# Edge attributes and window numbers in PSUM as one operand of the one-hots and selectors

### What is the reference?

```python
h_s = s @ lin1_ws * a * _inv(S_IN)
h_v = jnp.einsum('nci,cd->ndi', v, lin1_wv) * a[:, :, None] * _inv(V_IN)
hid = jax.nn.silu(edge_scalars @ fc_w1 * _inv(R))
w = hid @ fc_w2 * _inv(FC_HID)
w1, w2, w3, w4, w5 = jnp.split(w, [64, 128, 160, 192], axis=-1)
es = h_s[edge_src]
ev = h_v[edge_src]
e0 = edge_attr[:, :1]
e1 = edge_attr[:, 1:4]
m_s1 = w1 * es * e0
m_s2 = w4 * jnp.einsum('eci,ei->ec', ev, e1) * _inv(3)
m_v1 = (w2 * es)[:, :, None] * e1[:, None, :]
m_v2 = w3[:, :, None] * ev * e0[:, :, None]
m_v3 = w5[:, :, None] * jnp.cross(ev, e1[:, None, :]) * _inv(2)
...
agg_s = jax.ops.segment_sum(mid_s, edge_dst, num_segments=n) * inv_nn
agg_v = jax.ops.segment_sum(mid_v, edge_dst, num_segments=n) * inv_nn
...
x = _layernorm(x + ...)
```

### What was edited?

The attributes are no longer loaded whole into SBUF: SyncE loads those of one pass (one pair of units) at a time. PE copies them, by a product with the identity, into PSUM, behind the MLP weights in banks 0 and 2. DVE copies the window's node numbers once into the last 32 columns of the same banks, before PE's projection starts. `point` now reads the node numbers, and `select` the attributes, from PSUM; the other operand of each stays in SBUF, as does the result. `point` waits for the MLP weights of its half. The second `point` moves behind the first `add_sums`; the register steps of `advance` move ahead of the last two products, and those for the attributes' semaphore go.

```diff
-    attr = sb("attr", [P, (pairs + 2) * PAIR_ATTR])
+    attr = sb("attr", [P, PAIR_ATTR])
...
+    BEHIND = 2 * W_COLS
+    attr_ps = [banks[i][:, BEHIND:BEHIND + n * COMP] for i, n in ((0, HALF), (2, SLOTS - HALF))]
+    iota_ps = [banks[i][:, 512 - WINDOW:512] for i in (0, 2)]
...
-            sp.wait_ge(s_attr, 16)
-            sp.dma_start(attr[:, PAIR_ATTR:], attr_d[:, PAIR_ATTR:]).then_inc(s_attr, 16)
...
+                    sp.wait_ge(s_w, it * NG + (4 - NG))
+                    sp.dma_start(attr[:, :], attr_d[:, bass.ds(following * PAIR_ATTR, PAIR_ATTR)]).then_inc(s_attr, 16)
                     for half in range(len(HALVES)):
...
+            dve.wait_ge(s_const, 2)
+            for io in iota_ps:
+                nc.vector.tensor_copy(io, iota[:, :]).then_inc(s_iota_ps, 1)
...
-                io = iota[:, :].rearrange("p (j n) -> p j n", j=1).to_broadcast([P, n, WINDOW])
+                io = iota_ps[half].rearrange("p (j n) -> p j n", j=1).to_broadcast([P, n, WINDOW])
                 dve.wait_ge(s_rel, it + 1)
+                dve.wait_ge(s_w, it * NG + 2 * (half + 1))
                 nc.vector.tensor_tensor(hot, io, r, ALU.is_equal).then_inc(s_onehot, 1)
...
-            def select(it, v, half, attributes):
+            def select(it, v, half):
...
-                dve.wait_ge(s_attr, attributes)
                 dve.wait_ge(s_agg, it * NG + 4 * (half + 1))
-                e = attr[:, bass.ds((v * SLOTS + a) * COMP, n * COMP)].rearrange("p (j k n) -> p j k n", k=COMP, n=1)\
-                    .to_broadcast([P, n, COMP, WINDOW])
+                e = attr_ps[half].rearrange("p (j k n) -> p j k n", k=COMP, n=1).to_broadcast([P, n, COMP, WINDOW])
...
-                    dve.reg_alu(attr_reg, v * 16 + 16, 32, ALU.min)
-                    attributes = dve.snap(attr_reg, min_val=16, max_val=32)
                     point(it, v, 0)
-                    select(it, v, 0, attributes)
+                    select(it, v, 0)
                     multiply(it, 0)
-                    point(it, v, 1)
                     multiply(it, 1)
                     add_sums(it, 0, at_node(0))
+                    point(it, v, 1)
                     multiply(it, 2)
                     move_window(v, 0, j)
-                    select(it, v, 1, attributes)
+                    select(it, v, 1)
...
+                    advance(dve, pair_reg, pass_reg, step_reg, v, j)
                     multiply(it, 6)
                     first_guess(it)
                     multiply(it, 7)
-                    advance(dve, pair_reg, pass_reg, step_reg, v, j)
...
+            pe.wait_ge(s_iota_ps, 2)
             for i in range(node_tiles):
...
                 live = [slots_of(2 * q + ab, last_pair) for ab in (0, 1)]
+                if q < 2:
+                    pe.wait_ge(s_attr, it * 16 + 16)
+                    a = q * HALF * COMP
+                    n = attr_ps[q].shape[1]
+                    nc.tensor.matmul(attr_ps[q], ident[:, :], attr[:, a:a + n], start=True, stop=True)
...
+            pe.wait_ge(s_const, 1)
             mlp_pair(0, 0)
```

More of the change, by code:

```diff
@@ L237, in build @@
     sums_ps = banks[4:6]
+    BEHIND = 2 * W_COLS
+    attr_ps = [banks[i][:, BEHIND:BEHIND + n * COMP] for i, n in ((0, HALF), (2, SLOTS - HALF))]
+    iota_ps = [banks[i][:, 512 - WINDOW:512] for i in (0, 2)]
+    assert BEHIND + HALF * COMP <= 512 - WINDOW
     turned_ps = banks[6]
@@ L290, in build @@
     s_zeroed = sem("accumulators_zeroed")
+    s_iota_ps = sem("window_numbers_in_psum")
     s_sums_zero = sem("unit_sums_zeroed")
@@ L886, in _ @@
                     dve.register("window_b") as window_b, dve.register("vector_pair") as pair_reg, \
-                    dve.register("vector_pass") as pass_reg, dve.register("vector_step") as step_reg, \
-                    dve.register("attributes") as attr_reg:
+                    dve.register("vector_pass") as pass_reg, dve.register("vector_step") as step_reg:
                 windows = (window_a, window_b)
@@ L938, in _ @@
                 point(it, v, 0)
-                select(it, v, 0, 32)
+                select(it, v, 0)
                 multiply(it, 0, True)
-                point(it, v, 1)
                 multiply(it, 1, True)
                 add_sums(it, 0, at_node(0))
+                point(it, v, 1)
                 move_window(v, 0, j)
-                select(it, v, 1, 32)
+                select(it, v, 1)
                 multiply(it, 2, True)
```

### What does the profiler show before the change?

How to read it: one execution, slowest core, us unless ns; L and a number is a source line. 1 busy time by engine, 2 the same in 40 slices (tenths; PEclk the granted TensorE clock), 3 DMA queues, 4 the chain that set the end, 5 groups by cost and what they waited for, 6 DMA issues and landing times.

```text
span 1081.6 us, 36638 instructions
## 1 busy us (share of the span) xinstructions
PE 916.4 (85%) x10536; PEld 605.0 (56%) x10536; DVE 768.6 (71%) x2319; ACT 417.8 (39%) x1195; POOL 800.3 (74%) x827
## 2 busy tenths in 40 slices
PE   8688888888888888888888888888888888889886
PEld 7455555555565555555555555555555555655554
DVE  6576767776777777776777777777767777777775
ACT  5333343434343434343434343434343434343432
POOL 4677777777777777777777777777777777777772
PEclk9899999999999999999999999999999999999998
DMA  9343434343434343333333333434343434343431
GB/s 289 94 108 96 111 96 111 96 110 99 108 99 106 101 104 101 104 106 99 106 101 107 98 107 98 109 98 109 96 110 95 110 96 109 98 110 95 110 95 33
DMA packets 119285, 114.28 MB, mean 106 GB/s; under 512 B 51522, under 2 KB 97804, under 8 KB 119148
## 3 DMA queue, kind: packets, MB, share of 16 engines
q0 software_dynamic: 38688, 66.08, 23.6%
q1 hardware_dynamic: 52140, 31.97, 10.9%
q10 hardware_dynamic: 28448, 16.13, 5.1%
HBM read 107.18 MB, written 6.92 MB: 105 GB/s over the span
## 4 chain that ended last, share of the span: by engine, by line
POOL 43%; issue 39%; DMA 7%; DVE 6%; PE 2%; POOLq 1%; DVEq 1%; SPq 0%; ACT 0%; ACTq 0%
POOL arena L474 43%; DMA arena<-h_table,index 6%; DVE arena L779 3%; DVE arena L770 1%; DMA acc_k<-xb_dram 1%; POOLq L470 1%; PE bank L1115 0%; PE bank L1027 0%; DVEq L898 0%; DVEq L322 0%; PE bank L1029 0%; DMA index<-src_dram 0%; PE bank L1079 0%; POOLq L326 0%; POOLq L481 0%
## 5 line engine op out<-in xcount | busy, mean ns | idle before, releaser
L474 POOL DMA_INDIRECT arena<-h_table,index x806 | 787.3, 977 | 261.2 <-issue 238.5
L1079 PE MATMUL bank<-arena,selector 128*32 128x192 f32 (+2 forms) x6448 | 363.1, 332 | 117.6 <-DVE arena L779 117.6
L1079 PEld LDWEIGHTS bank<-arena,selector 128*32 128x32 f32 x6448 | 235.1, 110 | 180.5 <-DVE arena L779 144.8
L779 DVE TENSOR_TENSOR arena<-bank,arena 128x288 f32<-128x288 f32 x806 | 331.6, 446 | 0.0
L770 DVE TENSOR_TENSOR arena<-bank,arena 128x256 f32<-128x256 f32 x461 | 178.9, 388 | 178.9 <-DMA arena<-h_table,index 173.4
L1053 PE MATMUL bank<-weights,hidden 64*128 64x224 f32 x1614 | 225.6, 392 | 0.0
L1053 PEld LDWEIGHTS bank<-weights,hidden 64*128 64x128 f32 x1614 | 141.4, 193 | 115.9 <-issue 111.0
L809 DVE TENSOR_TENSOR selector<-arena,attr 128x1024 f32<-128x1024 f32 x116 | 126.7, 1092 | 20.3 <-DVE arena L796 12.7
L1040 PE MATMUL bank<-edges,weights 128*128 128x512 f32 x232 | 127.7, 635 | 14.4 <-DMA edges<-edges_dram 10.9
L529 ACT ACTIVATE hidden<-bank 128x512 f32<-128x512 f32 x116 | 63.1, 544 | 149.3 <-PE bank L1040 149.3
L560 ACT ACTIVATE acc_t<-acc_k 128x512 f32 x57 | 35.9, 630 | 202.3 <-DVE acc_c L830 202.3
(11 more groups left out here) (106 smaller groups left out, 502.0 us busy)
## 6 DMA issues: line engine op xcount, KB each, us to landing
edges<-edges_dram SPq DMA_DIRECT2D x58, 256.0 KB
arena<-h_table,index POOLq DMA_INDIRECT x806, 2.6
edges<-edges_dram SPq DMA_DIRECT2D x58, 192.0 KB
rows_in<-rows_dram ACTq DMA_DIRECT2D x57, 80.5 KB
out_dram<-normed ACTq DMA_DIRECT2D x57, 80.0 KB
xa_t<-xa_dram ACTq DMA_DIRECT2D x57, 64.0 KB
index<-src_dram SPq DMA_DIRECT2D x174, 2.0 KB
attr<-attr_dram SPq DMA_DIRECT2D x1, 1652.0 KB, 9.1
```

The source lines that it names most:

```text
L474: pool.indirect_dma_start(out=gathered[:, j, :], out_offset=None, in_=table, in_offset=bass.IndirectOffsetOnAxis(ap=index[g // 2][:, col:c ...
L779: last = nc.vector.tensor_tensor(bass.AP(arena, products_at + (2 * g + k) * PROD, [[ARENA, P], [KIND_STEP, 3], [V_CH, 3], [1, V_CH]]), kin ...
L1079: last = nc.tensor.matmul(sums_ps[ab][c * WINDOW:(c + 1) * WINDOW, to:to + count * length], selector[:, j * P + c * WINDOW:j * P + (c + 1) ...
```

### How fast was the old version?

| | before |
|---|---|
| time, median of 3 runs | 1085.37 us (1083.9 to 1086.09) |
| the profiled execution, its span | 1083.54 us, 1081.6 us |
| busy: PE, POOL, DVE, ACT | 916.4, 800.3, 768.6, 417.8 us |
| chain that ended last: POOL, issue, DMA, DVE | 43%, 39%, 7%, 6% |
| TensorE clock granted, mean | 0.972 |

### What was predicted before the run?

POOL was taken to bound the loop: 806 gathers x (0.977 + 0.30) us is 1029 us of the 1081.6 us span. Shorter gathers were to save 25 us: 1085.4 - 25 is 1060 us, 1054 to 1068 in 8 of 10 cases.

### What happened to the run time?

Slower: a run takes 5.4% more time than it did.

The changed kernel takes 1146.78 us (median of 4 runs, 1137.68 to 1159.02), the kernel before 1085.01 us beside it; the ratio is 1.054, with a 95% interval of 1.047 to 1.061. Slower by 5%, where 1060 us was forecast.

What follows compares the result with a forecast made beforehand.

Steps and rivals of the forecast that it cites:

- the loads of attributes and the moved register steps lie off this path: SyncE's attribute loads and the moved register steps: said to lie off POOL's path of gathers; no time given to them.
- PE's room: PE at 85% busy waits for DVE's products; a pass of 17.5 us was said to have room for 0.45 us more.
- The slower way that was named: PE becomes the pacer, its added work on the path against only part of the gain: about 1095 us; slower 0.06.
- the one-hots' wait: DVE's one-hots now wait for PE's MLP weights; named in the slower way, where PE becomes the pacer.
- the added 26 us: PE's 116 small products with the identity, at 0.22 us each: 26 us in all, on the path if PE paces.
- The gathers' part: POOL's gathers: held near their start by DVE operations with both operands in SBUF; a PSUM operand would free them.
- The gain hoped for: POOL's gathers falling from 977 to 942 ns, x 806: up to 28 us, of which 25 were counted.
- The start: Before the loop: projection waits for node-number copies, but the large attribute load leaves; perhaps 1 us either way.

### Why was the prediction wrong?

**The main cause: the attributes' load was put, with a wait on PE's progress, ahead of the edge loads in SyncE's queue; the edges come late, PE stands still for 1.95 us a pass in the mean, its granted clock falls to half behind the gap in 54 of 56 passes, and PE becomes the pacer.** With that load and its wait moved behind the edge loads, nothing else changed, the kernel took 1053.19 us instead of 1146.78. With the queue left as it was and the gap filled with six products that nothing uses, it took 1053.79 us and the clock was 0.994 instead of 0.885, although the edges' product came no earlier after PE's work before it (2.16 us in the mean, 1.95 in the changed kernel). So nearly all of the 93 us is the halved clock.

The rows give its size. In the timeline of the changed kernel the edges' product of a pass, two instructions, took 2.07 us at the low level and 1.12 at the high one; over 1.5 us it was in 36 of 58 passes, in 2 with the load behind the edges, in none with the gap filled. In 19 more passes of the changed kernel the clock fell later, 1.1 to 1.6 us after that product's start. In all it was at the low level for 265 us, against 23 with the load behind the edges. A pass took 19.24 us in the mean against 17.53; over 56 passes that is 96 us, the whole difference of the two profiled spans (1147.4 and 1051.4 us).

The gap comes back in every pass because the edges are issued on PE's own progress. SyncE waits for PE's MLP weights (56 passes, 85.4 us), spends 0.77 us on the attributes' load and the steps around it, and in the pass followed in the trace the edges land 2.83 us after their issue, while PE has only 1.8 us of other work. That a slower PE brings on the next gap was not shown: with the gap filled SyncE was held by the same wait in 49 passes, and the clock stayed up.

This is the pattern that the Trainium skill describes in TensorE: Matmul & The Clock Gate, section "HAM oscillation — how this bites in real kernels": a wait for a DMA ahead of each tile, after which each tile starts with a slow clock. The trace agrees that such a wait is followed by a low clock, in 54 of 56 passes; the waits that the page describes are longer than the 1.95 us here.

**The step that failed: "the loads of attributes and the moved register steps lie off this path".** The load was put at nothing without a reason, and what stands behind it in the same queue was not asked. It cost 92 us there: with its wait left ahead of the edges and only the load moved behind them, the kernel took 1055.25 us. The profile before gave a warning: PE already waited for edges 41 times, 10.9 us in all, so they landed with nothing to spare, and a delay in front of them could reach PE. That the register steps lie off the path was not tried by itself; they are all in the kernel of 1053.19 us.

**PE's room was reckoned at a clock that was not kept.** The two products with the identity, which copy a pass's attributes to PSUM, were put at 0.22 us each, 0.45 a pass. The row that gave 0.22 us counts single instructions, and a float32 product here is two; in the changed kernel one took 0.33 us from its start to the next product (507.88 to 508.21), so about 0.67 a pass. A pass had room even for that: in the kernel with the load behind the edges they were all there. But the sum took PE's 85% busy time as fixed, and a PE at half its clock has no room. The products are no cause by themselves, though part of the price: with the late edges kept and these products left out of the passes (later passes then use the first one's attributes) the kernel took 1082.33 us, 64 less than the changed kernel and 29 more than with the load and its wait moved.

**The slower way that was named had the right pacer and the wrong route.** "PE becomes the pacer" came true, but not by the one-hots' wait or the added 26 us: both remain in the kernel of 1053.19 us. The clock was not in that sum, and so its 1095 us fell 52 short.

**The gathers' part was right.** It said that a gather is held near its start by an operation of DVE with two SBUF operands. The gathers' mean fell from 977 to 946 ns in the changed kernel, where it bought nothing, since PE set the pace. With the load and its wait moved it is 948 ns, and the kernel gains; with the operands put back in SBUF beside that, 996 ns and 1094.89 us. The Trainium skill has this in GPSIMD Engine Reference, section "1. Specifications": GpSimd's SBUF interfaces are shared with VectorE and contend with its instructions of two SBUF inputs. The runs agree, at 48 ns a gather in the mean.

**The gain hoped for was a little small.** 25 us were forecast, and with the load and its wait moved the medians side by side differ by 33.6 us (1086.82 and 1053.19). The profiled spans differ by 30.2 (1081.6 and 1051.4): 29 ns x 806 = 23 from the gathers, and 5.4 because the first gather starts at 24.4 us instead of 29.8. The start was put at 1 us either way; the large load of attributes that left it is the likely reason, since with that load and the SBUF operands back the first gather starts at 29.1 us, but the load was not put back alone.

**What was thought after the result, and fell.** The wait ahead of the edges, added alone to the kernel before, changed nothing (1086.55 us): PE is ahead there, and it held SyncE in only 4 passes. With the wait kept ahead and only the load moved behind the edges, the kernel took 1055.25 us, although PE stood 84.2 us for edges; the load's place makes the difference between a gap of 1.5 us in the mean, after which the clock fell in 9 of 56 passes, and one of 1.95, after which it fell in 54. The length of a gap does not settle it alone: in the kernel with only the load moved, gaps of 1.8 to 2.0 us came both with and without a fall. Why stays open.

### What carries over to other kernels?

A small load is not free because it is small: ask what stands behind it in its queue, and whether the condition that it waits for comes from the engine that needs what stands behind. Put the urgent load first, and a load with a late condition last.

When an engine that was off the path becomes the pacer, look at its granted clock before its work: mean times of unchanged products (743 against 596 ns here) show it. To tell a wait from the clock that it costs, fill the gap with work that nothing uses; if the time falls and the awaited load comes no earlier, the clock was the loss.

### What was not expected of the hardware?

PE's clock fell in 54 of 56 passes after gaps of about 2 us (1.95 in the mean) in an engine that was 89% busy. Standing for edges mostly without that fall cost almost nothing: 84.2 us of waiting in a kernel of 1055.25 us, and 54.9 in one of 1053.19. And six more products a pass, 1.6 us of PE's time, made a kernel 8% faster (1053.79 against 1146.78 us).
